# A fused window-attention, MLP and spectral-mixing kernel: values behind the next head's first grid, edges' values behind them

## The chip, the cores and the metric

The kernel runs on one core of one Trainium2 chip. The metric is the device time of one execution in microseconds (us). TensorE multiplies, VectorE (DVE) and ScalarE (ACT) read its results out of PSUM, GpSimd (POOL) does small preparations and issues DMAs, and SyncE (SP) issues DMAs.

## The reference

Two layers run one after the other on x of shape (4, 16, 16, 192). The change lies in the attention of the first.

```python
h = layernorm(x); h = pad(h, 28 x 28); xw = windows of 14 x 14          # 4 images x 4 windows, N = 196
q, k, v = split(xw @ qkv_w + qkv_b)                                       # 12 heads of 16
bias = q . rel_pos_h (rows) + q . rel_pos_w (columns)
attn = softmax(q @ k.T * 16**-0.5 + bias)
x1 = x + (attn @ v) @ proj_w + proj_b
x = x1 + gelu(layernorm(x1) @ fc1_w + fc1_b) @ fc2_w + fc2_b
# second layer: x + inverse Hartley transform of
# soft_shrink(two block-diagonal layers of the Hartley transform of x)
```

## The kernel before, in words

Every engine has its program written out by hand, with semaphores between them. All PSUM traffic goes through eight banks of 128 x 512 fp32. `bank_order()` gives every use of a bank a key such as `("S", h, u)`; `is_full(key)`, `is_read(key)` and `is_free(key)` are waits on that bank's two counters, so the uses of one bank follow each other strictly.

The attention is a loop of rounds n = 0 to 14, with six steps u = 0 to 5 in each. Round n works on several heads at once:

- Scores S of head n (L1407 for the four 14 x 14 grids, L1411 for the two "edge" pieces, the part of each image outside its first window). VectorE finds the negative maximum of each row (L1155), one reduce for each step, in banks 0, 1, 7 in turn. At the end of the round it rounds and splits the maxima (L1173, L1175), and `max_rows` (L1472) in the next round turns them to rows in bank 6. ScalarE copies them to `maxt` (L924), and SyncE's DMA puts them below head n's queries.
- Shifted, transposed scores E of head m = n - 3 (L1435), in the order of `E_ORDER = (4, 5, 0, 1, 2, 3)`: two edges at u = 0 and 1, four grids at u = 2 to 5, in banks 2, 3, 5 in turn. ScalarE takes their exponentials (L908 for grids into the single buffer `pg`, L914 and L915 for edges).
- Values of head m - 1: `values_g` (L1449, 16 records) multiplies `pg` into bank 4, and ScalarE copies the result to `ev` (L899). So no grid of head m may be exponentiated before `values_g(m - 1)` is full. For each pair of heads, when m is even (n is odd), `values_w` (L1464, 24 records) multiplies the edges into bank 6, and VectorE copies them out in `edges_kept` (L1135). In an odd round from n = 5 bank 6 is thus used by `("pvw", n // 2 - 2)` first and by `("mx", n - 1)` after it: `max_rows(n - 1)` can't start on TensorE before `edges_kept` has read the pair.

Head n + 6 uses head n's operand buffers. GpSimd issues their five DMAs (`load_k` L659, q L682, relative positions L686) when E of head n has been formed, at the end of round n + 3; head n + 6's scores wait for them.

In rounds 12 and 13 `tokens_g` (L1480) turns finished heads' values to tokens, and VectorE divides them by their sums (`over_sums`, L1099 and L1102); `tokens_w` (L1489) does so for the edges. After the loop come the last pair's edges, the last head's values and the last tokens, then the projection (L1551), the MLP and the second layer. GpSimd meanwhile prepares weights (L714, L718) and loads tables (L735) over the place of `pg` and some of the edges.

Of the kernel before, what the change touches and what calls it, by code (L numbers as in the profile page):

```python
# [45 lines left out]
NH, HD, WS = 12, 16, 14  # L46
# [5 lines left out]
WIN = WS * WS  # L52
# [170 lines left out]
def build(nc, a):  # L223
    place = bank_order()
    ctx = ExitStack()
    with ctx:
# [11 lines left out]
        def ps(key):  # L238
            return bank[place[key][0]]
# [4 lines left out]
        def emptied(key):  # L244
            return bank_free[place[key][0]]

        def is_full(key):
            return bank_full[place[key][0]], place[key][1] + 1
# [354 lines left out]
        def _(pool):  # L603
# [126 lines left out]
            pool.wait_ge(wbd_done, 4)  # L730
            nc.gpsimd.tensor_tensor(wps[:], wbd[:, 1, 0], wbd[:, 1, 1], ALU.add).then_inc(wps_done, 1)

            pool.wait_ge(*is_full(("pvw", NH // 2 - 1)))
            for dst, name in stage_tables:
                pool.dma_start(dst, a[name]).then_inc(tables_in, 16)  # L735
# [82 lines left out]
        def _(act):  # L818
# [68 lines left out]
            for n in range(NH + 4):  # L887
                for u in range(6):
                    if (n, u) in Q_STEPS:
                        q_high_part(1, Q_STEPS.index((n, u)))  # L890
                    if (n, u) in K_STEPS:
                        k_high_part(1, K_STEPS.index((n, u)))
                    if (n, u) in R_STEPS:
                        rel_high(1, *divmod(R_STEPS.index((n, u)), 2))
                    m, p = divmod(6 * n + u - E_LAG, 6)
                    if p == 2 and 1 <= m <= NH:
                        key = ("pvg", m - 1)
                        act.wait_ge(*is_full(key))
                        nc.scalar.copy(ev[:, m - 1], ps(key)[:, 0:WIN]).then_inc(emptied(key), 1)  # L899
                    if 0 <= m < NH:  # L900
                        e = E_ORDER[p]
                        key = ("E", m, e)
                        act.wait_ge(*is_full(key))
                        src = ps(key)
                        if e < 4:
                            if m >= 1:
                                act.wait_ge(*is_full(("pvg", m - 1)))
                            nc.scalar.activation(pg[:, e], src[0:HWIN, 0:2 * WIN], ACT.Exp,  # L908
                                                 scale=HD ** -0.5).then_inc(emptied(key), 1)
                        else:  # L910
                            if m >= 3:
                                act.wait_ge(*is_full(("pvw", (m - 3) // 2)))
                            dst, r0, r1 = (edges(m)[0], 112, 84) if e == 4 else (edges(m)[1], 128, 96)
                            nc.scalar.activation(dst[0:r0, 0:128], src[0:r0, 0:128], ACT.Exp, scale=HD ** -0.5)  # L914
                            nc.scalar.activation(dst[0:r1, 128:384], src[0:r1, 128:384], ACT.Exp,  # L915
                                                 scale=HD ** -0.5).then_inc(emptied(key), 1)
                    if u == 2 and 1 <= n <= NH:
                        h = n - 1
                        key = ("mx", h)
                        act.wait_ge(*is_full(key))  # L920
                        if h >= 2:
                            act.wait_ge(maxg_loaded[h % 2], 16 * (h // 2))
                            act.wait_ge(maxw_loaded[h % 2], 16 * (h // 2))
                        nc.scalar.copy(maxt[:, h % 2], ps(key)[0:32, 0:128]).then_inc(emptied(key), 1)  # L924
# [68 lines left out]
        def _(dve):  # L993
# [138 lines left out]
            def edges_kept(i):  # L1132
                key = ("pvw", i)
                dve.wait_ge(*is_full(key))
                nc.vector.tensor_copy(evw[:, i], ps(key)[:, 0:128]).then_inc(emptied(key), 1)  # L1135
# [7 lines left out]
                q_low(1, g)  # L1143
            for n in range(NH + 3):
                for u in range(6):
                    if u == 1 and n >= 5 and n % 2 == 1:
                        edges_kept((n - 5) // 2)
                    if n < NH:
                        key = ("S", n, u)
                        dve.wait_ge(*is_full(key))  # L1150
                        if u == 0 and n >= 2:
                            dve.wait_ge(max_split, n - 1)
                        rows, cols, width, at = (HWIN, 2, WIN, 2 * u) if u < 4 else (
                            (128, 1, KR - KB, 8), (128, 1, KN - KR, 12))[u - 4]
                        nc.vector.tensor_reduce(negmax[0:rows, n % 2, at:at + cols],  # L1155
                                                ps(key)[0:rows, 0:cols * width].rearrange("p (t k) -> p t k", t=cols),
                                                AX.X, ALU.max, negate=True).then_inc(emptied(key), 1)
                    if u > 0:
                        second_half(n, u - 1)
                    if n in (NH, NH + 1) and u in (2, 4):  # L1160
                        tokens_g(u // 2 - 1, n - NH)
                    if (n, u) in L_STEPS:
                        fc1_low(L_STEPS.index((n, u)))
                    if n == NH + 1 and u == 5:
                        tokens_w(0)
                if n < NH:
                    dve.wait_ge(*is_read(("S", n, 4)))
                    dve.wait_ge(*is_read(("S", n, 5)))
                    if n >= 2:
                        dve.wait_ge(*is_full(("mx", n - 2)))  # L1170
                    whole, parts = negmax[:, n % 2], negmax2[:, n % 2]
                    whole = whole.rearrange("p (a b) -> p a b", a=2)
                    nc.vector.tensor_copy(parts[:, :, 0].bitcast(F32R), whole).then_inc(max_high, 1)  # L1173
                    dve.wait_ge(max_high, n + 1)
                    nc.vector.tensor_tensor(parts[:, :, 1], whole, parts[:, :, 0], ALU.subtract).then_inc(max_split, 1)  # L1175
                second_half(n, 5)
            edges_kept(NH // 2 - 1)
            tokens_w(1)
            for u in range(2):
                tokens_g(u, 2)  # L1180
            for bp in (2, 0, 1):
# [126 lines left out]
        def _(pe):  # L1308
# [185 lines left out]
            for n in range(NH + 3):  # L1494
                first = maxima(n) if n < NH else None
                for u in range(6):
# [10 lines left out]
                        rel(1, *divmod(R_STEPS.index((n, u)), 2))  # L1507
                    if 0 <= m < NH:
                        next(second)
                    if p == 1 and 1 <= m <= NH:  # L1510
                        if m % 2 == 0:
                            values_w(m // 2 - 1)
                        values_g(m - 1)
                    if u == 1 and 1 <= n <= NH:
                        max_rows(n - 1)
                    if n in (NH, NH + 1) and u in (2, 4):
                        tokens_g(u // 2 - 1, n - NH)
                    if n == NH + 1 and u == 5:
                        tokens_w(0)
            values_w(NH // 2 - 1)  # L1520
            values_g(NH - 1)
            tokens_w(1)
            for u in range(2):
                tokens_g(u, 2)

# [237 lines left out]
```

## Time and profile before

| | us |
|---|---|
| median of 2 runs | 196.34 (196.0 to 196.68) |
| profiled execution, its own time | 195.87 |
| its span, first to last instruction | 193.9 |
| around the span | 1.97 |
| TensorE busy | 178.3 |
| VectorE busy | 116.8 |
| ScalarE busy | 86.3 |
| GpSimd busy | 69.9 |

The span is read by stages: what sets the end of one round of the attention need not set the next. All times below are from the span's start. The clock column is the share of 2.4 GHz that TensorE was granted: 1.00 is 2.4 GHz and 0.50 is 1.2 GHz.

### The profile page before, as it was taken

The numbers are of one execution on the slowest core, as the hardware profiler recorded it, in microseconds if no ns is written. First come the engines' busy times: TensorE is split into PE (matmuls) and PEld (weight loads), VectorE is DVE, ScalarE is ACT, GpSimd is POOL, SyncE is SP. The second block draws the span as 40 slices with busy tenths as digits, with TensorE's granted clock in tenths as the row PEclk, the third lists the DMA queues.
The fourth block names the chain that finished last, engine by engine and source line by source line (L and its number), as shares of the span: only waits on it lengthen the run. The fifth ranks groups of instructions, "written<-read, shape, count | busy, mean of one in ns | idle before, by whom it ended". The sixth has DMA issues, their size and how long they took to land.

```text
span 193.9 us, 4131 instructions
## 1 busy us (share of the span) xinstructions
PE 178.3 (92%) x1494; PEld 155.4 (80%) x1494; DVE 116.8 (60%) x307; ACT 86.3 (44%) x230; POOL 69.9 (36%) x126
## 2 busy tenths in 40 slices
PE   7999999995989399997998999999999989999892
PEld 7876996793978378876875997878999989889892
DVE  6828675999887527889664574730012265678632
ACT  3595646442677427785886202554200134062210
POOL 1723349999286704659706120650000000000000
PEclk9999999997599859999999999999999999999999
DMA  5791337997999993961053200000011251000015
GB/s 147 186 239 28 96 105 210 219 202 165 201 197 220 220 214 108 219 155 47 11 148 87 80 0 0 3 0 0 0 44 41 77 138 31 2 0 0 3 28 134
DMA packets 9741, 19.41 MB, mean 100 GB/s; under 512 B 2301, under 2 KB 6415, under 8 KB 9722
## 3 DMA queue, kind: packets, MB, share of 16 engines
q0 software_dynamic: 3936, 11.45, 25.1%
q1 hardware_dynamic: 5050, 7.24, 15.2%
q10 hardware_dynamic: 736, 0.46, 0.9%
q8 instruction: 12, 0.20, 0.5%
q14 instruction: 7, 0.06, 0.1%
HBM read 6.75 MB, written 1.57 MB: 43 GB/s over the span
## 4 chain that ended last, share of the span: by engine, by line
PE 48%; DVE 4%; issue 1%; ACT 1%; ACTq 0%
PE bank L1601 9%; PE bank L1618 8%; PE bank L1636 4%; PE bank L1551 3%; PE bank L1628 3%; PE bank L1435 3%; PE bank L1687 2%; PE bank L1674 2%; PE bank L1449 2%; PE bank L1698 2%; PE bank L1578 1%; PE bank L1657 1%; PE bank L1715 1%; PE bank L1714 1%; PE bank L1655 1%; PE bank L1480 1%
## 5 line engine op out<-in xcount | busy, mean ns | idle before, releaser
L1155 DVE TENSOR_REDUCE negmax<-bank 98x2 f32<-98x392 f32 (+1 forms) x72 | 34.7, 525 | 6.8 <-PE bank L1407 6.3
L1435 PE MATMUL bank<-qop,kop 128*98 128x196 f32 (+4 forms) x140 | 23.8, 272 | 0.1
L908 ACT ACTIVATE arena<-bank 98x392 f32<-98x392 f32 x48 | 21.2, 490 | 4.2 <-PE bank L1435 3.7
L1407 PE MATMUL bank<-kop,qop 126*98 126x196 f32 x80 | 17.7, 314 | 4.1 <-DMA qop<-arena 3.1
L1435 PEld LDWEIGHTS bank<-qop,kop 128*98 128x98 f32 (+4 forms) x140 | 20.1, 186 | 0.7 <-issue 0.6
L1601 PE MATMUL bank<-h2t,wf 96*128 96x512 f32 x72 | 17.4, 399 | 0.4 <-ACT h2t L937 0.4
L1407 PEld LDWEIGHTS bank<-kop,qop 126*98 126x98 f32 x80 | 12.2, 194 | 6.1 <-issue 3.5
L1601 PEld LDWEIGHTS bank<-h2t,wf 96*128 96x128 f32 x72 | 13.3, 188 | 3.9 <-issue 0.6
L1618 PE MATMUL bank<-wf,arena 128*128 128x192 f32 x96 | 15.8, 326 | 0.0
L1618 PEld LDWEIGHTS bank<-wf,arena 128*128 128x128 f32 x96 | 15.7, 190 | 0.1
L1240 DVE TENSOR_TENSOR arena<-bank,arena 128x384 f32<-128x384 f32 x4 | 2.2, 558 | 22.2 <-PE bank L1618 22.2
L659 POOL DMA_DIRECT2D kop<-arena x20 | 10.5, 533 | 13.8 <-ACT arena L908 9.0
L1367 PE MATMUL bank<-arena,wqkv 96*96 96x392 f32 (+1 forms) x48 | 15.2, 456 | 0.0
L612 POOL TENSOR_TENSOR rstd<-veps,mhalf 128x2 f32<-128x2 f32 (+1 forms) x6 | 5.2, 875 | 19.8 <-DVE veps L1005 19.8
L947 ACT ACTIVATE arena<-bank,f1s 128x512 f32<-128x512 f32 x12 | 8.2, 687 | 9.3 <-PE bank L1601 9.3
L1367 PEld LDWEIGHTS bank<-arena,wqkv 96*96 96x96 f32 x48 | 7.4, 163 | 5.0 <-issue 4.2
L1449 PE MATMUL bank<-arena 98*32 98x196 f32 x192 | 11.1, 350 | 0.0
L914 ACT ACTIVATE arena<-bank 112x128 f32<-112x128 f32 (+1 forms) x24 | 6.6, 274 | 8.5 <-PE bank L1435 8.5
L1342 PE MATMUL bank<-arena 96*84 96x64 f32 x128 | 10.4, 238 | 0.0
L1342 PEld LDWEIGHTS bank<-arena 96*84 96x84 f32 x128 | 10.2, 155 | 0.1
L953 ACT COPY arena<-bank 96x256 f32<-96x256 f32 x4 | 1.5, 368 | 18.0 <-PE bank L1628 18.0
L847 ACT CAST arena<-bank 84x64 fp32r<-84x64 f32 (+5 forms) x20 | 6.6, 422 | 5.5 <-PE bank L1342 5.5
(179 smaller groups left out, 389.2 us busy)
## 6 DMA issues: line engine op xcount, KB each, us to landing
kop<-arena POOLq DMA_DIRECT2D x20, 173.0 KB, 5.4
qop<-arena POOLq DMA_DIRECT2D x10, 227.5 KB, 6.9
qop<-arena SPq DMA_DIRECT2D x10, 130.0 KB, 4.6
qop<-arena POOLq DMA_DIRECT2D x10, 130.0 KB, 6.2
arena<-in_relw SPq DMA_DIRECT2D x2, 441.0 KB, 5.0
xt<-in_x_tok SPq DMA_DIRECT2D x4, 192.0 KB, 3.7
scratch<-arena SPq DMA_DIRECT2D x4, 192.0 KB, 2.0
k_last<-arena POOLq DMA_DIRECT2D x4, 173.0 KB, 3.8
```

The costliest lines, as they stand in the source:

```text
L659: pool.dma_start(raw(ko(h)[32 * copy:32 * copy + 32]), raw(k2[j:j + HH * (HD - 1) + 1:HH, f])).then_inc(k_loaded[h % NOK], 16)
L908: nc.scalar.activation(pg[:, e], src[0:HWIN, 0:2 * WIN], ACT.Exp, scale=HD ** -0.5).then_inc(emptied(key), 1)
L947: nc.scalar.activation(gl[:, m, 512 * n:512 * n + 512], ps(key)[:, :], ACT.Gelu, bias=f1s[:, m:m + 1]).then_inc(emptied(key), 1)
L1155: nc.vector.tensor_reduce(negmax[0:rows, n % 2, at:at + cols], ps(key)[0:rows, 0:cols * width].rearrange("p (t k) -> p t k", t=cols), AX.X ...
L1342: ins = mm(ps(key)[0:84, 64 * i:64 * i + 64], relw[:, axis, r % WS], rhs, start=True, stop=True)
L1367: ins = mm(ps(key)[0:CF, 0:c1 - c0], wqkv[:, c, C * x + CF * f:C * x + CF * f + CF], h1t[:, c, c0:c1], start=c == 0, stop=c == 1)
L1407: ins = mm(ps(key)[0:HWIN, WIN * t:WIN * t + WIN], qo(h)[0:126, c0:c0 + HWIN], ko(h)[0:126, WIN * u:WIN * u + WIN], start=True, stop=True)
L1435: ins = mm(ps(key)[0:rows, at:at + n], ko(h)[:, c0:c0 + rows], rhs, start=True, stop=True)
L1449: ins = mm(ps(key)[32 * b:32 * b + 32, 0:WIN], vaug[0:HWIN, 2 * b + c, h], pg[:, b, WIN * c:WIN * c + WIN], start=c == 0, stop=c == 1)
L1601: ins = mm(ps(key)[:, :], wf1[:, w, c, 128 * m:128 * m + 128], h2t[:, x, c, 512 * n:512 * n + 512], start=i == 0, stop=i == 5)
L1618: ins = mm(ps(key)[:, C * t:C * t + C], gl[:, m, 128 * (2 * n + t):128 * (2 * n + t) + 128], wf2[:, m], start=m == 0, stop=m == 5)
L1636: ins = mm(ps(key)[:, at:at + CF], src[:, s, 128 * j:128 * j + 128], cas[:, s], start=True, stop=True)
```

## The change

TensorE: in each round `values_g(m - 1)` moves from step 1 to step 2, behind the first grid of head m; `values_w` goes behind it instead of ahead of it; `max_rows(n - 1)` moves from step 1 to step 2 and so stands right behind them. ScalarE takes the exponential of the first grid before it copies `pvg(m - 1)` out. VectorE's `edges_kept` moves from step 1 to step 3. In rounds 12 and 13 `tokens_g` moves from steps 2 and 4 to 3 and 5. The last pair's `values_w` and `tokens_w` go into the last head's steps 4 and 5, ahead of `values_g(11)`. GpSimd's table loads also wait for `values_g(11)`.

```diff
@@ -730,6 +730,7 @@
             pool.wait_ge(wbd_done, 4)
             nc.gpsimd.tensor_tensor(wps[:], wbd[:, 1, 0], wbd[:, 1, 1], ALU.add).then_inc(wps_done, 1)
 
+            pool.wait_ge(*is_full(("pvg", NH - 1)))
             pool.wait_ge(*is_full(("pvw", NH // 2 - 1)))
             for dst, name in stage_tables:
                 pool.dma_start(dst, a[name]).then_inc(tables_in, 16)
@@ -893,10 +894,6 @@
                     if (n, u) in R_STEPS:
                         rel_high(1, *divmod(R_STEPS.index((n, u)), 2))
                     m, p = divmod(6 * n + u - E_LAG, 6)
-                    if p == 2 and 1 <= m <= NH:
-                        key = ("pvg", m - 1)
-                        act.wait_ge(*is_full(key))
-                        nc.scalar.copy(ev[:, m - 1], ps(key)[:, 0:WIN]).then_inc(emptied(key), 1)
                     if 0 <= m < NH:
                         e = E_ORDER[p]
                         key = ("E", m, e)
@@ -914,6 +911,10 @@
                             nc.scalar.activation(dst[0:r0, 0:128], src[0:r0, 0:128], ACT.Exp, scale=HD ** -0.5)
                             nc.scalar.activation(dst[0:r1, 128:384], src[0:r1, 128:384], ACT.Exp,
                                                  scale=HD ** -0.5).then_inc(emptied(key), 1)
+                    if p == 2 and 1 <= m <= NH:
+                        key = ("pvg", m - 1)
+                        act.wait_ge(*is_full(key))
+                        nc.scalar.copy(ev[:, m - 1], ps(key)[:, 0:WIN]).then_inc(emptied(key), 1)
                     if u == 2 and 1 <= n <= NH:
                         h = n - 1
                         key = ("mx", h)
@@ -1143,7 +1144,7 @@
                 q_low(1, g)
             for n in range(NH + 3):
                 for u in range(6):
-                    if u == 1 and n >= 5 and n % 2 == 1:
+                    if u == 3 and n >= 5 and n % 2 == 1:
                         edges_kept((n - 5) // 2)
                     if n < NH:
                         key = ("S", n, u)
@@ -1157,12 +1158,15 @@
                                                 AX.X, ALU.max, negate=True).then_inc(emptied(key), 1)
                     if u > 0:
                         second_half(n, u - 1)
-                    if n in (NH, NH + 1) and u in (2, 4):
+                    if n in (NH, NH + 1) and u in (3, 5):
                         tokens_g(u // 2 - 1, n - NH)
                     if (n, u) in L_STEPS:
                         fc1_low(L_STEPS.index((n, u)))
                     if n == NH + 1 and u == 5:
                         tokens_w(0)
+                    if n == NH + 2 and u == 5:
+                        edges_kept(NH // 2 - 1)
+                        tokens_w(1)
                 if n < NH:
                     dve.wait_ge(*is_read(("S", n, 4)))
                     dve.wait_ge(*is_read(("S", n, 5)))
@@ -1174,8 +1178,6 @@
                     dve.wait_ge(max_high, n + 1)
                     nc.vector.tensor_tensor(parts[:, :, 1], whole, parts[:, :, 0], ALU.subtract).then_inc(max_split, 1)
                 second_half(n, 5)
-            edges_kept(NH // 2 - 1)
-            tokens_w(1)
             for u in range(2):
                 tokens_g(u, 2)
             for bp in (2, 0, 1):
@@ -1507,19 +1509,21 @@
                         rel(1, *divmod(R_STEPS.index((n, u)), 2))
                     if 0 <= m < NH:
                         next(second)
-                    if p == 1 and 1 <= m <= NH:
+                    if p == 2 and 1 <= m <= NH:
+                        values_g(m - 1)
                         if m % 2 == 0:
                             values_w(m // 2 - 1)
-                        values_g(m - 1)
-                    if u == 1 and 1 <= n <= NH:
+                    if u == 2 and 1 <= n <= NH:
                         max_rows(n - 1)
-                    if n in (NH, NH + 1) and u in (2, 4):
+                    if n in (NH, NH + 1) and u in (3, 5):
                         tokens_g(u // 2 - 1, n - NH)
                     if n == NH + 1 and u == 5:
                         tokens_w(0)
-            values_w(NH // 2 - 1)
+                    if n == NH + 2 and u == 4:
+                        values_w(NH // 2 - 1)
+                    if n == NH + 2 and u == 5:
+                        tokens_w(1)
             values_g(NH - 1)
-            tokens_w(1)
             for u in range(2):
                 tokens_g(u, 2)
```

## Rows read from the trace of the kernel before

**Rows 1.** The page: its head and the busy times.

```profile
span 193.9 us, 4131 instructions
...
PE 178.3 (92%) x1494; PEld 155.4 (80%) x1494; DVE 116.8 (60%) x307; ACT 86.3 (44%) x230; POOL 69.9 (36%) x126
```

**Rows 2.** Instructions in order of time, TensorE: start us, length us, what, idle before.

```profile
67.90 0.61 PE L1407 MATMUL bank<-kop,qop 126*98 126x196 f32 x2 [3.06 <-DMA qop<-arena]
...
74.58 0.39 PE L1407 MATMUL bank<-kop,qop 126*98 126x196 f32 x2
...
78.08 0.40 PE L1407 MATMUL bank<-kop,qop 126*98 126x196 f32 x2
...
79.08 0.87 PE L1464 MATMUL bank<-arena 112*32 112x128 f32 x24
79.76 0.85 PE L1449 MATMUL bank<-arena 98*32 98x196 f32 x16
80.55 0.28 PE L1472 MATMUL bank<-first,negmax 128*32 128x128 f32 x1
80.58 0.43 PE L1407 MATMUL bank<-kop,qop 126*98 126x196 f32 x2
...
81.04 0.34 PE L1407 MATMUL bank<-kop,qop 126*98 126x196 f32 x2
...
81.92 0.35 PE L1435 MATMUL bank<-qop,kop 128*98 128x196 f32 x2
82.24 0.40 PE L1407 MATMUL bank<-kop,qop 126*98 126x196 f32 x2
...
86.19 0.40 PE L1407 MATMUL bank<-k_last,q_last 126*98 126x196 f32 x2 [0.40 <-DMA q_last<-arena]
...
89.80 0.28 PE L1472 MATMUL bank<-first,negmax 128*32 128x128 f32 x1 [1.07 <-DVE arena L1135]
...
103.00 0.87 PE L1449 MATMUL bank<-arena 98*32 98x196 f32 x16
...
104.40 1.05 PE L1480 MATMUL bank<-first,arena 128*98 128x128 f32 x8 [0.15 <-ACT arena L899]
```

**Rows 3.** The same view, VectorE.

```profile
80.01 0.29 DVE L1135 COPY arena<-bank 128x128 f32<-128x128 f32 x1 [0.38 <-PE bank L1464]
...
82.93 0.17 DVE L1173 CAST negmax<-negmax 128x16 fp32r<-128x16 f32 x1
...
84.55 1.79 DVE L1155 TENSOR_REDUCE negmax<-bank 98x2 f32<-98x392 f32 x4 [0.28 <-PE bank L1407]
86.43 2.09 DVE L1173 CAST negmax<-negmax 128x16 fp32r<-128x16 f32 x1
...
88.99 0.55 DVE L1155 TENSOR_REDUCE negmax<-bank 98x2 f32<-98x392 f32 x1
89.47 0.28 DVE L1135 COPY arena<-bank 128x128 f32<-128x128 f32 x1
89.66 2.43 DVE L1155 TENSOR_REDUCE negmax<-bank 98x2 f32<-98x392 f32 x5
```

**Rows 4.** The same view, GpSimd.

```profile
78.70 0.99 POOL L659 DMA_DIRECT2D k_last<-arena  x2 [0.58 <-ACT arena L908]
...
80.99 0.56 POOL L686 DMA_DIRECT2D q_last<-arena  x1 [0.16 <-issue]
...
85.50 2.91 POOL L714 TENSOR_TENSOR wf<-wf_raw,ln 96x768 fp32r<-96x768 f32 x2
```

**Rows 5.** Stretches of 1 us: busy by engine (x instructions), TensorE clock, DMA, GB/s.

```profile
66.00:67.00 1.00, 0.00 (x0) 0.00 (x0) 0.00 (x0) 0.00 (x0) 0.85 (x2) 0.91 1.04 223
...
73.00:74.00 1.00, 1.00 (x10) 1.00 (x9) 0.70 (x2) 0.44 (x2) 0.00 (x0) 0.67 0.37 105
```

**Rows 6.** Instructions in order of time, ScalarE.

```profile
91.02 1.25 ACT L908 ACTIVATE arena<-bank 98x392 f32<-98x392 f32 x3
...
101.20 1.66 ACT L908 ACTIVATE arena<-bank 98x392 f32<-98x392 f32 x4
```

## The prediction

> **What bounds the kernel now.** I read the page first: TensorE is busy for 178.3 of 193.9 us [rows 1]. From the last values of head 11 on, the chain that ended last is almost TensorE alone, so what the change adds or takes before that point is handed to the end whole, and nothing later can absorb it. What counts is therefore when `values_g(11)` starts, 103.00 now [rows 2]. Then I read the attention by rounds in order of time, each from its first score matmul to the next round's. The reader should see three kinds of stretch. (a) Up to round 7 the transfers set the pace: TensorE stands 3.06 us before head 7's scores at 67.90, for a query transfer [rows 2], with the DMA engines' share above 1.0 [rows 5]. (b) Round 7 is run mostly at the lower of the two clock levels, 1.2 GHz: the granted clock is 0.91 in the microsecond from 66, so it fell at about 66.8, and 0.67 in the one from 73, so it rose at about 73.7 [rows 5]. (c) From 74.58 on TensorE is full: an even round (no pair's edges) takes 78.08 - 74.58 = 3.50 us and an odd one 82.24 - 78.08 = 4.16 [rows 2].
>
> **Part 1: grid, then values, in every round.** No instruction is added or removed. VectorE's reduce waits 0.28 us in round 10 (84.55) for the third score, because `values_g` and `max_rows` stand ahead of it [rows 3], and TensorE in turn starts head 10's scores 0.32 us after its last grid (82.24 - 81.92), where its matmuls follow at half of that (0.35 for the two) [rows 2]. So 0.14 us of each full-speed round is this handshake, I take it: third score, two reduces, bank 0 free, next head's scores. After the change the third score is issued ahead of the values and VectorE has three reduces to do under them. Its work per round, 3.50 - 0.28 = 3.22 us, fits in TensorE's own 3.50 - 0.14 = 3.36. Even round: -0.14. ScalarE: the exponential of the first grid waits for the values as before, and the copy of `pvg` that stood ahead of it moves behind; the order costs the grid chain nothing, since the first grid is already formed. Nobody waits sooner for the maxima: the loads that carry them have over a round of slack, which hides the later `max_rows`.
>
> **Part 2: the pair's edges directly ahead of `max_rows` (odd rounds from 5).** Before, `values_g` (0.79 us from its start to `max_rows`) lay between `values_w` and `max_rows` and hid VectorE's copy: the copy ran 80.01 to 80.30, `max_rows` started at 80.55 [rows 2, 3]. That cover is gone. Both use bank 6, so TensorE now stands at `max_rows` for the copy, with the fourth score, three grids and everything else queued behind it. The wait: `values_w` ends at 79.08 + 0.87 = 79.95, the copy starts 0.06 later and takes 0.29, and a waiting `max_rows` starts 0.05 after a copy's end (89.47 + 0.28 = 89.75 to 89.80), together 0.40 from the last matmul's end [rows 2, 3]. Without a wait a follower starts between 0.19 (79.95 to 79.76) and 0.06 us (80.61 to 80.55) before the end of such a group [rows 2]. The stall is thus 0.46 to 0.59; I take 0.53. Odd round: +0.53 - 0.14 = +0.39, i.e. 4.55. A pair of rounds, 7.66 before, becomes 7.91.
>
> **Where it is hidden.** Rounds 5 and 6 (+0.39 - 0.14) end in the 3.06 us stand before round 7, whose end is set by transfers already queued: 0. Round 7 at 1.2 GHz: the 0.53 us of standing falls in slow time, so it costs 0.27 if the clock rises when it did; the stand before it begins 0.25 later, and if fall and rise shift with it that is some 0.13 more. +0.4. Round 8: -0.05 (its scores could start only 0.06 sooner). So round 9 starts 0.35 late, and round 10 0.35 + 0.39 = 0.74 late. Round 10 would hand 0.60 on, but head 11's scores already stand 0.40 for their transfer (86.19), issued from 78.70, when round 8 has ended [rows 2, 4]. That chain shifts by 0.35 only, and 0.60 - 0.40 = 0.20 is less: round 11 starts 0.35 late.
>
> **Part 3: round 11.** Now VectorE's rounding of head 10's maxima takes 2.09 us, 86.43 to 88.52, where the same instruction takes 0.17 in a round before (82.93); GpSimd's two weight multiplies run from 85.50 to 88.41 [rows 3, 4]. It begins in the first of them and ends after the second. These follow head 11's keys and so shift by 0.35, and with them the end of the rounding. Before, the split, one reduce and the copy led to `max_rows` at 89.80, 1.07 us late [rows 2, 3]. Now three reduces stand ahead of the copy: two more at 0.48 each (88.99 to 89.47), +0.96. But the third score and the first grid (0.46 us, 80.58 to 81.04) no longer follow `max_rows`. Fourth score: +0.35 + 0.96 - 0.46 = +0.85 [rows 2, 3].
>
> **Part 4: the tail.** The first grid of head 9, which came behind values and `max_rows`, is done by then: 0.18 of the work behind them is gone from the chain. Against that ScalarE becomes tight: its three exponentials of 0.4 each [rows 6] now end some 0.1 before or after TensorE needs the bank; together -0.25, an estimate. Round 13 repeats in the same length. In round 14 `values_w(5)` and `tokens_w(1)` move ahead of `values_g(11)`. Before, `values_w(5)` hid the last exponentials (end 101.20 + 1.66 = 102.86; `values_g(11)` 103.00), and `tokens_w(1)` hid the copy that `tokens_g` waits for at 104.40 [rows 2, 6]. Afterwards ScalarE is the bound: `values_g(10)` starts one more grid (0.2) later than round 14's start gives, four exponentials and a copy follow it as now. So `values_g(11)` is between 0.5 and 0.8 late; I take 0.6. `tokens_w(1)` and its wait for VectorE's copy lie in the exponentials' shadow; if that cover were gone they would cost their 0.4. Delaying `tokens_g` by a step changes the order, not the work. The table loads on GpSimd wait 1 us longer; the tables are read only by the second layer (L1628), so that costs nothing; behind them on that queue stand the sum of b2 and the second normalisation's scales, which are due after the projection.
>
> Sum: 0.35 (rounds 7 to 10) + 0.50 (round 11) - 0.25 (tail) = +0.6. On the profiled execution that is 195.87 + 0.6 = 196.5. The median shown, 196.34, lies 0.47 above it, so 196.9 is what I give.
>
> **A rule weighed.** The Trainium skill, "SBUF — State Buffer", section "Who interferes with whom", says that a VectorE copy or cast in a two-port mode and a GpSimd instruction take a shared port pair under an exclusive lock, the later one blocked until the earlier instruction is finished. By that, VectorE should have got in between the two multiplies; the trace shows it did not. If in the changed kernel the rounding, which comes at 87.1 by my rounds, finds the gap between them, this is rival B, whose time is worked out there from rows.
>
> **Rivals.**
> - A: the stall behind the pair is small. If the copy were hidden (0 instead of 0.53), odd rounds gain 0.14 too: round 7 to 10 about -0.2, round 11 and the tail -0.1 to +0.3. Time 196.2. For it: 0.53 is built from modelled ends of matmuls. Against: the same bank and a direct order on both engines.
> - B: VectorE gets in between. The two multiplies last 1.45 each, so shifted by 0.35 they run 85.85 to 87.30 to 88.76; the rounding came 4.19 after round 10's start (82.24 to 86.43), so it comes at about 87.1 now and could run at 87.3 [rows 2 to 4]. Round 11 is then an ordinary odd round without the 1.07: 0.35 + 0.39 - 1.07 = -0.33, and 0.18 less behind it: 0.5 early, 195.8. Against it: in the trace it did not get in.
> - C, the slower one: the added stand in round 7 postpones the rise of the clock. The slow stretch from 66.8 to 73.7 [rows 5] is 6.9 us; as much again would do half its work, +3.4. With the +0.6 that is +4.0, 200.3. It decides if the standing lets the clock stay down at 73.7; a partial delay gives 197.5 to 199. Against it: the stand of 0.53 is small beside the work of the six microseconds around it. The Trainium skill, "TensorE: Matmul & The Clock Gate", section "What's actually happening", says that activity releases the throttle, which is the rule that speaks against this change.
> - D: the stand before round 7 begins 0.25 us later and the clock doesn't fall. Rounds 7 and 8 took 10.18 us against 7.66 at full speed [rows 2]; up to 2.5 us would come back: 194.4. Against: 2.8 us of standing remain, and the clock fell some 2.0 after TensorE had stopped (67.90 - 3.06 = 64.84) [rows 2, 5].
>
> **How the numbers follow.** Forecast 0.50, A 0.20, B 0.12, C 0.08 (half of it the full delay), D 0.06, the rest for what I have not seen. 196.9 is the likeliest. The range takes in A and B, the bounds of the stall (0.46 to 0.59 in three rounds that count) and a partial C: 195.3 to 198.4. A difference under 2% (3.9 us) is about what a measurement of this kernel can tell from none, and only the full C is outside it upward, D with another gain downward: faster 0.02, same 0.94, slower 0.04.
>
> **What would show it.** `max_rows` in rounds 7, 9 and 11 idle before it for VectorE's copy, some 0.4 to 0.6 us; VectorE no longer idle 0.28 before the third reduce, but before the fourth; even rounds of 3.36 us and odd ones of 4.55; the stand before head 7 at about 2.8 us, ending near 67.9; that before head 11 nearly gone or the same end plus 0.35; the rounding in round 10 still 1.5 us or more. I am wrong if `max_rows` doesn't wait, if the clock's stretches move, or if head 7's transfer lands at another time.

## The result, and the profile after

| | before | after |
|---|---|---|
| median, us | 196.12 (26 runs, 193.79 to 198.49) | 198.76 (27 runs, 195.68 to 202.21) |
| ratio after / before | | 1.0074, 95% interval 1.0037 to 1.0110 |
| profiled execution, its own time | 195.87 | 199.29 |
| its span | 193.9 | 197.3 |

By the verdict at 2% the kernel is the same; the interval says that it became slower by 0.4 to 1.1%. The ratio leaves out each kernel's executions that lie more than 1.5% above its fastest (15 of the changed kernel's 27, its profiled one among them, and 6 of the other's 26), while the medians hold all: by the ratio the change costs 196.12 x 0.0074 = +1.5 us, by the medians +2.6.

The page of the changed kernel. TensorE is busy for 1.6 us more than in [rows 1] with the same 1494 instructions, and idle for 17.4 us instead of 15.6; as the ends of matmuls are modelled, the split between the two is rough.

```profile
span 197.3 us, 4132 instructions
...
PE 179.9 (91%) x1494; PEld 156.9 (80%) x1494; DVE 116.7 (59%) x307; ACT 86.7 (44%) x230; POOL 69.9 (35%) x126
```

TensorE in order of time (start us, length us, what, idle before), against [rows 2]:

```profile
60.63 0.28 PE L1474 MATMUL bank<-first,negmax 128*32 128x128 f32 x1 [0.41 <-DVE arena L1136]
```

```profile
66.37 0.43 PE L1437 MATMUL bank<-qop,kop 128*98 128x196 f32 x2 [3.06 <-DMA qop<-maxt]
...
69.43 0.53 PE L1409 MATMUL bank<-kop,qop 126*98 126x196 f32 x2
...
73.58 0.28 PE L1474 MATMUL bank<-first,negmax 128*32 128x128 f32 x1 [0.42 <-DVE arena L1136]
...
74.80 0.39 PE L1409 MATMUL bank<-kop,qop 126*98 126x196 f32 x2
75.03 0.38 PE L1437 MATMUL bank<-q_last,k_last 128*112 128x128 f32 x3
...
78.22 0.40 PE L1409 MATMUL bank<-kop,qop 126*98 126x196 f32 x2
78.58 0.43 PE L1437 MATMUL bank<-qop,kop 128*112 128x128 f32 x3
...
81.75 0.28 PE L1474 MATMUL bank<-first,negmax 128*32 128x128 f32 x1 [0.41 <-DVE arena L1136]
...
83.57 0.39 PE L1409 MATMUL bank<-kop,qop 126*98 126x196 f32 x2 [0.49 <-DMA qop<-arena]
...
86.99 0.39 PE L1409 MATMUL bank<-k_last,q_last 126*98 126x196 f32 x2
...
91.71 0.40 PE L1474 MATMUL bank<-first,negmax 128*32 128x128 f32 x1 [1.61 <-DVE arena L1136]
91.76 0.68 PE L1409 MATMUL bank<-k_last,q_last 126*98 126x196 f32 x2
...
106.38 0.87 PE L1451 MATMUL bank<-arena 98*32 98x196 f32 x16
107.78 1.05 PE L1482 MATMUL bank<-first,arena 128*98 128x128 f32 x8 [0.52 <-ACT arena L917]
```

`max_rows` (L1474) now stands for VectorE's copy (L1136) in rounds 5, 7 and 9, 0.41 or 0.42 us each time, as forecast, and 1.61 us in round 11, where it stood 1.07 before. The stand of 3.06 us near 66 has changed its place: it is before the first grid of head 3 in round 6 and waits for the maxima's transfer; head 7's scores then start at 69.43 without a wait. Head 11's scores no longer stand, but head 10's do, 0.49 us. The last idle time, 0.52 before the last tokens, was 0.15.

VectorE, GpSimd and ScalarE in the same view, against [rows 3, 4, 6]:

```profile
86.28 1.32 DVE L1156 TENSOR_REDUCE negmax<-bank 98x2 f32<-98x392 f32 x3 [0.77 <-PE bank L1409]
87.69 1.79 DVE L1177 CAST negmax<-negmax 128x16 fp32r<-128x16 f32 x1
...
89.96 1.50 DVE L1156 TENSOR_REDUCE negmax<-bank 98x2 f32<-98x392 f32 x3
91.38 0.28 DVE L1136 COPY arena<-bank 128x128 f32<-128x128 f32 x1
```

```profile
86.46 2.90 POOL L714 TENSOR_TENSOR wf<-wf_raw,ln 96x768 fp32r<-96x768 f32 x2
```

```profile
77.95 1.25 ACT L905 ACTIVATE arena<-bank 98x392 f32<-98x392 f32 x3
```

The rounding (L1177) again starts inside the first of GpSimd's two multiplies and ends behind the second, 89.48 after 89.36. Three reduces, 89.96 to 91.46, stand between it and the copy. The reduce that waited 0.28 before now waits 0.77 in the even round 10: it is the fourth, behind values and `max_rows`. In round 9 head 6's first edge (78.58) starts 0.36 after the scores of head 9 (78.22), and in round 8 0.23 after (74.80, 75.03): in round 9, as in rounds 5, 6 and 11, its bank waits for ScalarE's exponential of the second grid, the first of the three from 77.95.

Stretches of 1 us (length, busy time of PE, PEld, DVE, ACT, POOL, then granted clock, DMA share, GB/s), against [rows 5]:

```profile
67.00:68.00 1.00, 1.00 (x20) 0.65 (x13) 0.00 (x0) 0.27 (x1) 0.00 (x0) 0.91 0.88 187
...
71.00:72.00 1.00, 1.00 (x16) 0.82 (x19) 0.82 (x2) 0.55 (x2) 0.85 (x3) 0.88 0.62 205
...
91.00:92.00 1.00, 0.29 (x2) 0.29 (x3) 0.66 (x2) 0.00 (x0) 1.00 (x3) 0.86 0.00 0
...
95.00:96.00 1.00, 1.00 (x18) 0.54 (x17) 0.00 (x0) 0.56 (x3) 1.00 (x3) 0.93 0.00 0
```

The clock is at 1.2 GHz from about 67.8 to 71.2, only half as long as the 6.9 us in [rows 5], and once more from 91.7, behind the 1.61 us stand, to 95.1. With the stretch that each kernel has earlier (46.3 to 53.2 before, 47.3 to 54.2 after) both profiles spend the same 13.7 us at 1.2 GHz between 45 and 110. The account of the two profiles, as the delay of the changed kernel at each point:

| point | before | after | delay |
|---|---|---|---|
| head 7's scores | 67.90 | 69.43 | 1.53 |
| head 8's | 74.58 | 74.80 | 0.22 |
| head 9's | 78.08 | 78.22 | 0.14 |
| head 10's | 82.24 | 83.57 | 1.33 |
| head 11's | 86.19 | 86.99 | 0.80 |
| fourth score of head 11 | 90.29 | 91.76 | 1.47 |
| `values_g(11)` | 103.00 | 106.38 | 3.38 |
| last instruction | 193.9 | 197.3 | 3.4 |

Of the 1.91 us between the fourth score and `values_g(11)`, 3.4 us at half clock explain 1.7. Over the whole span the clock separates the two profiles much less: the slow time is equal, only that 1.1 us of it was standing before (66.8 to 67.9), which by an estimate from these rows makes 0.5 of the 3.4 us.

### The profile page after: what moved, and what is told of

Its sections match the earlier page's. It is cut to its first block, busy times and chain, and to the rows that moved or that the text cites. A ratio compares the mean times of both kernels' runs of the same rounds, so it can differ in the third digit from the quotient of the medians.

```text
span 197.3 us, 4132 instructions
## 1 busy us (share of the span) xinstructions
PE 179.9 (91%) x1494; PEld 156.9 (80%) x1494; DVE 116.7 (59%) x307; ACT 86.7 (44%) x230; POOL 69.9 (35%) x126
## 4 chain that ended last, share of the span: by engine, by line
PE 48%; DVE 4%; issue 1%; ACT 1%; ACTq 0%
PE bank L1605 9%; PE bank L1622 8%; PE bank L1640 4%; PE bank L1437 3%; PE bank L1555 3%; PE bank L1632 3%; PE bank L1691 2%; PE bank L1678 2%; PE bank L1451 2%; PE bank L1702 2%; PE bank L1582 1%; PE bank L1661 1%; PE bank L1718 1%; PE bank L1719 1%; PE bank L1659 1%; PE bank L1482 1%
## 5 line engine op out<-in xcount | busy, mean ns | idle before, releaser
L1437 PE MATMUL bank<-qop,kop 128*98 128x196 f32 (+4 forms) x140 | 25.3, 289 | 3.1 <-DMA qop<-maxt 3.1
L905 ACT ACTIVATE arena<-bank 98x392 f32<-98x392 f32 x48 | 22.0, 495 | 13.3 <-PE bank L1451 11.0
L1437 PEld LDWEIGHTS bank<-qop,kop 128*98 128x98 f32 (+4 forms) x140 | 21.6, 202 | 4.1 <-DMA qop<-maxt 3.2
L1605 PE MATMUL bank<-h2t,wf 96*128 96x512 f32 x72 | 17.4, 399 | 0.4 <-ACT h2t L938 0.4
L1451 PE MATMUL bank<-arena 98*32 98x196 f32 x192 | 10.5, 335 | 0.1
L1344 PEld LDWEIGHTS bank<-arena 96*84 96x84 f32 x128 | 10.2, 155 | 0.1
```

Source lines behind the costliest of these rows:

```text
L1344: ins = mm(ps(key)[0:84, 64 * i:64 * i + 64], relw[:, axis, r % WS], rhs, start=True, stop=True)
L1437: ins = mm(ps(key)[0:rows, at:at + n], ko(h)[:, c0:c0 + rows], rhs, start=True, stop=True)
L1451: ins = mm(ps(key)[32 * b:32 * b + 32, 0:WIN], vaug[0:HWIN, 2 * b + c, h], pg[:, b, WIN * c:WIN * c + WIN], start=c == 0, stop=c == 1)
L1605: ins = mm(ps(key)[:, :], wf1[:, w, c, 128 * m:128 * m + 128], h2t[:, x, c, 512 * n:512 * n + 512], start=i == 0, stop=i == 5)
```

## The experiments

All twelve ran beside the kernel before. The medians hold all runs; the ratios are against the kernel before of the same session, with their intervals.

| kernel | median | median before | ratio |
|---|---|---|---|
| a: edges first | 198.76 (6 runs) | 195.78 | 1.0143 (1.0090 to 1.0197) |
| b: edges behind, in the kernel before | 196.60 | 195.78 | 1.0030 (0.9980 to 1.0080) |
| c: rows later | 196.09 | 195.78 | 1.0052 (1.0003 to 1.0100) |
| d: tail only, in the kernel before | 196.43 | 195.78 | 1.0036 (0.9999 to 1.0072) |
| e: changed, GpSimd waits | 197.59 | 195.89 | 1.0089 (1.0027 to 1.0152) |
| f: before, GpSimd waits | 195.09 | 195.89 | 0.9975 (0.9928 to 1.0022) |
| g: c, GpSimd waits | 194.54 | 195.89 | 0.9976 (0.9929 to 1.0023) |
| i: a, GpSimd waits | 196.32 | 195.89 | 1.0023 (0.9982 to 1.0064) |
| j: g without the tail's moves | 194.66 | 196.66 | 0.9905 (0.9861 to 0.9949) |
| k: f, weights loaded later | 196.36 (6 runs) | 196.66 | none given |
| l: j, weights loaded later | 200.72 (6 runs) | 196.66 | 1.0235 (1.0171 to 1.0299) |
| m: e, weights loaded later | 200.07 (6 runs) | 196.66 | 1.0170 (1.0099 to 1.0241) |

One kernel's own runs spread over some 4 us (the kernel before from 193.19 to 198.37 in one session of 35), so a single profile's total says little. The clock has a part in it: the slow stretch that begins between 45.5 and 49.2 in every profile lasts 3.4 us in e, 6.8 in the kernel before and the changed one, 10.2 in b, c, g, k, l and m, and 13.7 in j. What can be read in one profile are lengths between two points where no transfer or clock comes in. In each of the fourteen profiles the stretch from the first turned grid of outputs (L1535 before) to the end is 87.3 to 87.4 us: all differences arise before it.

**a. Edges first.**

```diff
 # changed kernel
-                        values_g(m - 1)
                         if m % 2 == 0:
                             values_w(m // 2 - 1)
+                        values_g(m - 1)
```

> The changed kernel, with values_w put ahead of values_g again (both still behind the first grid). Theory 1 (TensorE stands at max_rows for VectorE's copy of the pair, bank 6): with values_g between them the 0.41 us stand at max_rows in rounds 5, 7 and 9 is gone, odd rounds are about 4.2 us instead of 4.74, and the time is 0.4 to 1.0 us under the changed kernel's, about 196.0 to 197.0. Theory 2 (the time is lost to stretches at 1.2 GHz, wherever TensorE happens to stand): the stand of 1.6 us before max_rows in round 11 remains, and with it the clock's fall there; the time stays within 0.4 us of the changed kernel's.

TensorE and the granted clock:

```profile
89.49 0.28 PE L1474 MATMUL bank<-first,negmax 128*32 128x128 f32 x1 [1.77 <-DVE arena L1136]
```

```profile
92.00:93.00 1.00, 1.00 (x14) 0.60 (x16) 0.00 (x0) 0.40 (x2) 0.92 (x3) 0.50 0.03 5
```

The 0.41 us stands of rounds 5, 7 and 9 are gone, and its round 7 takes 4.08 us. But in round 11 `max_rows` stands 1.77 us, for the three reduces behind the late rounding, and the clock falls behind it, from 91.2 to 94.7, 3.4 us as in the changed kernel. The time did not improve: its ratio, 1.0143, is above the changed kernel's. Theory 1 alone fails on this.

**b. Edges behind, in the kernel before.**

```diff
 # kernel before, step 1
-                        if m % 2 == 0:
-                            values_w(m // 2 - 1)
                         values_g(m - 1)
+                        if m % 2 == 0:
+                            values_w(m // 2 - 1)
```

> The kernel before, with values_w put behind values_g alone (all else as it was, max_rows directly behind it). Theory 1: a stand of 0.4 to 0.5 us at max_rows in rounds 5, 7 and 9, odd rounds of 4.6 us instead of 4.16, total +0.4 to +1.0 over before. Theory 2: the stands are too short to move the clock, total within 0.4 us of before.

```profile
78.10 0.40 PE L1407 MATMUL bank<-kop,qop 126*98 126x196 f32 x2
...
81.05 0.28 PE L1472 MATMUL bank<-first,negmax 128*32 128x128 f32 x1 [0.41 <-DVE arena L1135]
...
82.74 0.40 PE L1407 MATMUL bank<-kop,qop 126*98 126x196 f32 x2
```

Round 9 is 82.74 - 78.10 = 4.64 us instead of 4.16, +0.48, by this one exchange: the stall of part 2, whose bounds were 0.46 to 0.59. In the time it is +0.8 by the medians, but the interval of the ratio holds 1.

**c. Rows later.**

```diff
 # changed kernel, TensorE and ScalarE's copy alike
-                    if u == 2 and 1 <= n <= NH:
+                    if u == 3 and 1 <= n <= NH:
                         max_rows(n - 1)
```

> The changed kernel, with max_rows (and ScalarE's copy of it) one step later, behind the fourth score and the second grid. Theory 1: these two, some 0.45 us, cover VectorE's copy; no stand at max_rows in rounds 5, 7 and 9, odd rounds of 4.2 to 4.3 us, and in round 11 the third score's successors go on during the late rounding, so 0.8 to 1.5 us under the changed kernel. Theory 2: clock stretches decide; no clear difference.

VectorE's rounding, and TensorE's fourth score and `max_rows` in round 11:

```profile
85.94 0.78 DVE L1177 CAST negmax<-negmax 128x16 fp32r<-128x16 f32 x1
```

```profile
88.22 0.43 PE L1409 MATMUL bank<-k_last,q_last 126*98 126x196 f32 x2
...
88.95 0.28 PE L1474 MATMUL bank<-first,negmax 128*32 128x128 f32 x1
```

No stand at `max_rows` in rounds 5, 7 and 9, where it follows 0.48 behind the fourth score, and one of some 0.25 us in round 11 (0.73). Odd rounds take 4.21 us where no transfer comes in, and the time is 2.7 us less than the changed kernel's by the medians (196.09 to 198.76), 0.4 by the ratios (1.0052 to 1.0074), whose intervals overlap. It does not reach the kernel before: its interval begins at 1.0003. The rounding here came in GpSimd's second multiply (83.71 to 86.61 for both) and took 0.78: it ends behind that one, 86.72.

**d. Tail only, in the kernel before.**

```diff
 # kernel before, TensorE (VectorE's edges_kept and tokens_w in step 5 alike)
+                    if n == NH + 2 and u == 4:
+                        values_w(NH // 2 - 1)
+                    if n == NH + 2 and u == 5:
+                        tokens_w(1)
-            values_w(NH // 2 - 1)
             values_g(NH - 1)
-            tokens_w(1)
```

GpSimd's table loads wait for `values_g(11)` too, as in the change.

> The kernel before, with only the last pair's edges and their tokens moved into the last head's steps 4 and 5 (and the table loads' wait). Theory 1: values_w(5) then no longer hides the last exponentials; values_g(11) starts when the last one is done, within 0.2 us of before, and tokens_w(1) no longer stands in the shadow of the copy: total 0 to +0.4. Rival: the move takes 0.8 us of work out from between the last grid and values_g(11), total -0.4 to -0.8.

```profile
99.12 0.88 PE L1451 MATMUL bank<-arena 98*32 98x196 f32 x16
...
102.55 0.87 PE L1451 MATMUL bank<-arena 98*32 98x196 f32 x16
103.95 1.05 PE L1482 MATMUL bank<-first,arena 128*98 128x128 f32 x8 [0.52 <-ACT arena L900]
```

From `values_g(10)` to `values_g(11)` it takes 102.55 - 99.12 = 3.43 us, where it was 3.08 (99.92 to 103.00), +0.35; the time is +0.65 by the medians, with an interval that reaches 0.9999. The rival, a gain of 0.4 to 0.8, is not seen. The idle time of 0.52 before the tokens was 0.15: their cover, `tokens_w(1)`, is gone, though what they wait for comes no later behind `values_g(11)` (1.40 us both times).

**e. The changed kernel, GpSimd waits.**

```diff
             pool.wait_ge(wf1_in, 32)
+            pool.wait_ge(max_split, NH - 1)
             for c in range(2):       # the weight multiplies, L714
```

> The changed kernel, with GpSimd's weight multiplies and all behind them waiting until VectorE has rounded and split head 10's maxima (max_split at 11). Theory 3 (most of the loss comes from round 11, where the late rounding plus three reduces make TensorE stand 1.6 us and the clock falls behind it): the rounding takes 0.2 us, the stand at max_rows in round 11 is 0.41 as in the other odd rounds, no slow stretch near 92; 2 to 3 us under the changed kernel. Theory 1 (the 0.41 us stand in each odd round is the loss): only the 1.2 us longer stand of round 11 goes, -1.0 to -1.3 and the clock as it falls.

VectorE's rounding and TensorE's `max_rows` in round 11:

```profile
86.79 0.17 DVE L1178 CAST negmax<-negmax 128x16 fp32r<-128x16 f32 x1
```

```profile
86.09 0.40 PE L1410 MATMUL bank<-k_last,q_last 126*98 126x196 f32 x2
...
89.62 0.28 PE L1475 MATMUL bank<-first,negmax 128*32 128x128 f32 x1 [0.41 <-DVE arena L1137]
89.66 0.42 PE L1410 MATMUL bank<-k_last,q_last 126*98 126x196 f32 x2
...
98.05 0.60 PE L1483 MATMUL bank<-first,arena 128*98 128x128 f32 x4
98.65 0.66 PE L1492 MATMUL bank<-first,arena 128*128 128x128 f32 x4
...
99.94 0.88 PE L1452 MATMUL bank<-arena 98*32 98x196 f32 x16
...
103.18 0.87 PE L1452 MATMUL bank<-arena 98*32 98x196 f32 x16
104.57 1.05 PE L1483 MATMUL bank<-first,arena 128*98 128x128 f32 x8 [0.52 <-ACT arena L918]
```

The collision is gone (0.17 us instead of 1.79), the stand is 0.41, and no slow stretch follows it. The medians give -1.2 us, what theory 1 had said, but the ratio to the kernel before is 1.0089 against the changed kernel's 1.0074, so by it nothing is gained. Theory 3, 2 to 3 us, had too much either way.

**f. The kernel before, GpSimd waits.**

The edit is that of e.

> The kernel before, with the same wait on GpSimd. Theory 3: the stand of 1.07 us before max_rows in round 11 goes; there is no clock fall behind it to save, so -0.7 to -1.1 against before. Rival: GpSimd's work, a microsecond later, collides with head 11's rounding or makes the MLP's low weights late, and the time is that of before.

```profile
85.06 0.40 PE L1408 MATMUL bank<-k_last,q_last 126*98 126x196 f32 x2
...
88.03 0.34 PE L1408 MATMUL bank<-k_last,q_last 126*98 126x196 f32 x2
...
102.17 1.05 PE L1481 MATMUL bank<-first,arena 128*98 128x128 f32 x8 [0.15 <-ACT arena L900]
```

-0.8 by the medians, as expected in size, though the ratio's interval (0.9928 to 1.0022) holds 1. No stand in round 11. With e it gives the change's cost from round 11 on, with neither collision nor clock in it: from head 11's scores to its fourth score 88.03 - 85.06 = 2.97 in f and 89.66 - 86.09 = 3.57 in e, +0.60; from there to the last tokens 14.14 in f and 14.91 in e, +0.77. In the total the intervals of e and f do not meet: 1.0089 against 0.9975, or 2.2 us; the spans of the two profiles, both with 6.8 us at 1.2 GHz before 110, differ by 194.1 - 191.7 = 2.4. So the change costs some 2.2 us with no collision in round 11 at all.

**g. Rows later, GpSimd waits.** Both edits, c and e.

> The changed kernel with max_rows one step later and GpSimd's wait, both. If both causes are independent it has no stand at max_rows in any round: 0 to 0.4 us under the one with max_rows later alone (there the rounding took only 0.78 us in its profile), some 1 us under before: about 195.

194.54: 1.5 us under c by the medians and the ratios, more than the 0 to 0.4 expected, though the intervals overlap. The expectation rested on the one profile of c, with its rounding of 0.78 us; in the five other profiles that have the collision it lasted 1.8 to 2.1. Whether c's other executions are like these isn't known. The comparison that tells most is g with e, which differ by `max_rows`' place alone: 0.9976 against 1.0089, 2.2 us by the ratios and 3.1 by the medians, and the two intervals do not meet, though by little (1.0023 and 1.0027). With a score and a grid to cover VectorE's copy there is no stand at `max_rows` in g's profile, and with the rest of the change in place g is as fast as f (0.9975).

**i. Edges first, GpSimd waits.** Both edits, a and e.

> The changed kernel with values_w ahead of values_g and GpSimd's wait. Against the changed kernel with the wait alone this differs by the order of the two value steps only, with the collision of round 11 gone from both. Theory 1: four stands of 0.41 us less, of which the transfers before heads 7 and 11 take part back: 0.4 to 1.2 us under it. Theory 2 (transfers and clock set the pace of these rounds): within 0.4 us of it.

196.32, 1.3 us under e by the medians and by the ratios (1.0023 to 1.0089), a little more than the 0.4 to 1.2 expected. The rows say why: the stands of 0.41 us in e's profile are not in this one. The size isn't settled, as the two intervals overlap. Against f it is 0.9 (ratios) to 1.2 us (medians) slower, and these intervals overlap as well.

**j. Rows later, GpSimd waits, the tail as before.**

```diff
 # g: values_w, tokens_w, edges_kept of the last pair behind the loop again, and
-                    if n in (NH, NH + 1) and u in (3, 5):
+                    if n in (NH, NH + 1) and u in (2, 4):
```

> The kernel with max_rows later and GpSimd's wait, with the last pair's values_w and tokens_w behind the loop and tokens_g in steps 2 and 4, as before the change. Theory: these two parts of the change cost 0.4 to 0.8 us (the edges' tokens no longer lie under the copy of head 11's values, and tokens_w(0) stands for a division): the time from round 11's start to the last tokens falls from 17.98 to about 17.3 us, the total by 0.4 to 0.8. Rival: they cost nothing, and what d_tail_only showed was chance: same total, same stretch.

```profile
98.22 0.88 PE L1451 MATMUL bank<-arena 98*32 98x196 f32 x16
...
101.25 0.87 PE L1451 MATMUL bank<-arena 98*32 98x196 f32 x16 [0.26 <-ACT arena L906]
...
102.64 1.05 PE L1482 MATMUL bank<-first,arena 128*98 128x128 f32 x8 [0.15 <-ACT arena L918]
```

From head 11's scores (85.03) to the last tokens 17.61 us, 0.37 less than g's 17.98: half of what was expected. The totals don't show it: the medians are 194.54 and 194.66, and the intervals of g and j overlap. `values_g(11)` waits 0.26 for the last exponential here, so ScalarE is the bound even behind the old order of the last pair; part 4 expected that of the changed order only. This is the best kernel against the kernel before of its own session, 0.9905, the only interval under 1; that kernel before was slower here (196.66) than beside g (195.89).

**k, l, m. The MLP's raw weights loaded behind head 9's operands.**

```diff
-                    if h == HH:
+                    if h == HH + 3:
                         for c in range(2):
                             pool.dma_start(wf1_raw[:, c], ...)
```

> The kernel before with GpSimd's wait, and the MLP's raw weights (2 x 288 KB) loaded behind head 9's operands instead of head 6's. Theory (transfers set the pace up to round 7): 0.58 MB less ahead of head 7's operands at some 215 GB/s is 2.7 us, so the stands of 3 us in rounds 6 and 7 shrink to under 1 us, and the total falls by 1.5 to 3 us. Rival: the transfers of rounds 6 and 7 are late for their own issue times; less than 0.5 us is gained.

> The same later load, on the kernel with max_rows later, GpSimd's wait and the tail as before. If its odd and even rounds (4.2 and 3.4 us) are as short as they were, it is 0.3 to 1.0 us under the kernel before with the wait and the later load: the best of all.

> The changed kernel with GpSimd's wait and the later load. Against the kernel before with both it shows the change without the stand before round 7 to hide it and without round 11's collision: four stands of 0.41 us, ScalarE's 0.1 in each odd round, minus 0.1 in each even one, and 0.5 in the tail: +2.0 to +2.8 us.

TensorE in k:

```profile
67.50 0.40 PE L1408 MATMUL bank<-kop,qop 126*98 126x196 f32 x2 [0.90 <-DMA qop<-arena]
...
76.16 0.40 PE L1408 MATMUL bank<-kop,qop 126*98 126x196 f32 x2 [0.95 <-DMA qop<-arena]
78.86 0.47 PE L1436 MATMUL bank<-qop,kop 128*112 128x128 f32 x3 [2.30 <-DMA qop<-maxt]
```

In k the stands of rounds 6 and 7 come to 0.90 us, where f, the same kernel without the later load, has 3.06 in sum (1.19, 1.10 and 0.77), head 8's scores start at 71.66 instead of 73.74 (74.58 in the kernel before), and the clock doesn't fall there. So the transfers do set the pace up to there. But nothing is won: head 9's and head 6's transfers now stand TensorE 0.95 and 2.30 us in round 9, which takes 8.31 us, and head 11's scores start at 87.97. In l and m it is worse (rounds 9 of 9.73 and 9.49 us). A stretch at 1.2 GHz came with these stands, 3.4 us in k and 6.8 in l and m. The same bytes, placed in the next full stretch of the queues, cost as much or more; the expectation of 1.5 to 3 us missed that. l was expected to be the best of all, 0.3 to 1.0 us under k, and is 4.4 above it. m against k is +3.7 by medians of six, beyond the 2.0 to 2.8 expected, and l, which has none of the stands at `max_rows`, is as slow: these three say something of transfers, little of the change.

## Why the prediction was right or wrong

**The frame held.** 196.9 with 195.3 to 198.4 was forecast, slower by 0.6 us; the ratio makes it 197.6, the medians 198.76, which is outside that range by 0.4. The sign was right and the size too small: +0.6 against +1.5 to +2.6. That the ratio's value lies in the range owes to the range's width, which was made for the clock and for rivals, not to the terms: each of the three (0.35, 0.50, -0.25) came out larger, 0.80, 0.67 and, without the clock, 0.77. That the end after the attention is handed on whole is shown by the 87.3 to 87.4 us of all profiles.

**Part 1, the handshake.** Even rounds went from 3.50 to 3.42 (3.41 in a, e and i), -0.08 to -0.09 instead of -0.14; VectorE's wait moved behind the third reduce as said. The prediction took 0.18 as the least distance from the last grid to the next scores; in the changed kernel it is 0.24 (77.98 to 78.22), which leaves 0.08 to gain. "The order costs the grid chain nothing" failed: ScalarE's exponentials end later, and in rounds 5, 6, 9 and 11 the next head's first edge waits 0.10 to 0.13 for its bank. In a and i such waits make round 8 take 3.60 and 3.59, more than before.

**Part 2, the stall: right.** 0.53 was taken; 0.41 of idle time shows in each odd round from 5 of e and m, and of the changed kernel but for round 11, and b gives +0.48 in a round. Rival A is out. An odd round was to take 4.55; with waits for ScalarE in it, 0.10 and more, it takes 4.65 (round 5 of e) to 4.75 (round 9).

**Where it is hidden: the place failed, the sum nearly held.** "Over a round of slack" for the maxima's loads was wrong. In the changed kernel head 3's transfer, issued at 57.61 by SyncE (start, length, what), is waited for until 66.37 in round 6.

```profile
57.61 1.27 SPq L573 DMA_DIRECT2D qop<-maxt  x1
```

The transfer took 8.8 us to be seen, with the DMA engines' share at 0.99 from 57 to 66, and in all twelve experiments' profiles TensorE stands for such a load somewhere between 63 and 83, 0.2 to 2.3 us long. The forecast's "ending near 67.9" missed by 1.5 us; the clock, slow for 3.4 us instead of 6.9, gave 1.3 of it back, net, before head 8, which is rival D in part. Round 11 started 0.80 late, not 0.35.

**Part 3, round 11: right in mechanism, +0.67 against +0.50** (0.80 to 1.47). Rival B is out: in the changed kernel, a, b and d the rounding starts in the first multiply and ends behind the second, 1.8 to 2.0 us, and never in between. The Trainium skill, "SBUF — State Buffer", section "Who interferes with whom", has the blocked engine wait until the other's instruction is finished. The trace agrees in that the rounding ends 0.1 us behind an end, and c, which began in the second multiply, fits it; but by the rule VectorE would have gone in after the first, and in none of the five profiles did it. The measurement decides. That the collision is GpSimd's is shown by e, f, g, i and j, where the rounding takes 0.17.

**Part 4, the tail: this is the step that failed.** It was put at -0.25 as an estimate. With neither collision nor clock, e against f shows +0.77 there. The last pair's new place is 0.35 of it: d, which moves only that, takes 0.35 longer from `values_g(10)` to the last tokens, the 0.4 that the prediction named for the case that the cover of `tokens_w(1)` is gone. Rounds 12 and 13 are 0.34: from `values_g(8)` to `values_g(10)` f takes 97.71 - 90.16 = 7.55 and e 99.94 - 92.05 = 7.89. There `tokens_w(0)` has come directly behind `tokens_g(1, 1)`, whose cover was the last grid: it starts 0.60 after it in e, 98.65 against 98.05, 0.40 being work. And head 10's first edge starts 0.47 behind the tokens ahead of it (93.96 to 94.43), where their work takes 0.35 (92.11 to 92.46 in f). The prediction had counted the tokens' delay as a change of order only. j against g, with both moves taken back, gives 0.37 and not 0.55, so these shares do not simply add up in that kernel.

**The clock: a missed place.** Rival C put an added slow stretch at round 7, with little chance. It came in round 11. In the changed kernel and in a, the stands of 1.61 and 1.77 us there are followed by one, 3.4 us at half speed in the first, 1.7 us; in before, b and d, with 1.07, 1.21 and 1.22, none is. It is 1.7 of what the changed kernel lost behind its fourth score, but not of the difference of the two spans, as the stretch near 68 was shorter by as much. Whether it comes in other executions isn't known: one of each kernel has a trace.

**What the theories are worth.** Neither explains all: the stall at the pair alone fails on a, round 11 alone on e. From the changed kernel to f, the kernel before without the collision, go three steps: the collision out (e), the order of values and edges back (i), all the rest of the change back (f). By the medians they are 198.76, 197.59, 196.32, 195.09, some 1.2 us each; by the ratios 1.0074, 1.0089, 1.0023, 0.9975. The last two steps together stand, with 2.2 us; how they share it, 1.3 and 0.9, does not, as the intervals of neighbours overlap, and the first step doesn't show in the ratios. The other way out of e is shorter: `max_rows` one step later (g) brings the same 2.2 us back alone. So with round 11's collision out, `max_rows` without a cover is worth the whole net loss; the prediction had the stall's length in one round, but let only 0.35 us of it come through by round 11. The tail's loss is in g too (17.98 us from head 11's scores to the last tokens, against 17.11 in f), and the rounds before make up for it. What the collision of round 11 costs the changed kernel in its typical time stays open between 0 and 1.2 us.

## What to carry to other kernels

Moving a step behind another frees the engine that waited and uncovers the one that the other step hid: list, for each result in a shared bank, what work lies between its producer and the next user of that bank, before and after. A chain that already stands late (here a rounding held up by another engine) hands on each instruction that is newly put on it, and a stand that grows may bring a slower clock behind it. While the queues were full here, a distance of a round and more was no slack for a transfer, and moving bytes to a later stretch only moved the stand.

## What the runs showed of the hardware

- A VectorE rounding to fp32r of 128 x 16 elements, 0.17 us alone, took 1.78 to 2.09 us when it began inside the first of two GpSimd multiplies of 1.45 us each that ran back to back, and ended 0.1 us behind the second (five profiles); begun in the second, it took 0.78 us and ended 0.1 us behind it as well (c).
- A stand of 2.91 us before head 7's scores in a, and of 2.32 in e, left different clocks: none fell in a, one did in e, and 3.06 us in the kernel before was followed by 6.9 slow microseconds, 3.06 in the changed kernel by 3.4. The length of a stand alone does not tell the loss.
- A small load of SyncE, 6.1 KB, issued at 57.61, let TensorE go on only at 66.37, 8.8 us later, with the DMA engines' share at 0.99.
